# Scores two groups ahead: reordering TensorE's token loop in a fused attention and FFN layer

### What is the reference?

```python
q = jnp.einsum('bsD,Ddh->bsdh', x, Wq) + bq
k = (jnp.einsum('bsD,Ddh->bsdh', x, Wk) + bk)[..., 0]
v = (jnp.einsum('bsD,Ddh->bsdh', x, Wv) + bv)[..., 0]
scores = jnp.einsum('bsdh,bse->bsde', q, k) * scale
p = jax.nn.softmax(scores, axis=-1)
o = jnp.einsum('bsde,bse->bsd', p, v)
out = jnp.broadcast_to(o[..., None], o.shape + (n_heads,))
...
x = _layernorm(x + attn(x))
base_out = jnp.einsum('btd,od->bto', x, base_W) + base_b
h = jnp.einsum('btd,erd->bter', x, A)
lora = jnp.einsum('bter,eor->bto', h * w[..., None], B) * SCALING
x = _layernorm(x + base_out + lora)
```

### What does the change do?

TensorE's loop is cut into two functions, sgrp (the scores of a group) and ndgrp (its numerator). The scores of groups 0 and 1 are issued first; then, for each group, its numerator and the scores of the group after next. The wait of the load of qf's next quarter changes from the numerators of the quarter before (s_nd) to its scores (s_sg). The waits on s_ex, which free pE and pF, and all other engines' code stay.

```diff
@@ -316,7 +316,7 @@
                     for qq in range(4):
                         ds_fo.wait(sy, t)
-                        sy.wait_ge(s_nd.h, max(0, 16 * t + 4 * qq))
+                        sy.wait_ge(s_sg.h, max(0, 16 * t + 4 * qq))
                         rows = scr_qk[t][32 * qq:32 * qq + 32, :]
@@ -356,12 +356,10 @@
-                    for grp in range(16):
-                        gp = grp % 2
-                        ps = pE if gp == 0 else pF
+                    def sgrp(grp):
+                        ps = pE if grp % 2 == 0 else pF
                         if grp % 4 == 0:
-                            qq = grp // 4
-                            ds_fi.wait(t_, 4 * t + qq)
+                            ds_fi.wait(t_, 4 * t + grp // 4)
                         t_.wait_ge(s_ex.h, max(0, 16 * t + grp - 1))
                         last = None
                         for j in range(8):
@@ -371,6 +369,9 @@
                                              qf[0:1, tok * 128:(tok + 1) * 128],
                                              start=True, stop=True)
                         s_sg.inc(last)
+
+                    def ndgrp(grp):
+                        gp = grp % 2
                         t_.wait_ge(s_ex.h, 16 * t + grp + 1)
                         t_.wait_ge(s_vi.h, 2 + t)
                         last = None
@@ -382,6 +383,13 @@
                                              start=True, stop=True)
                         s_nd.inc(last)
+
+                    sgrp(0)
+                    sgrp(1)
+                    for grp in range(16):
+                        ndgrp(grp)
+                        if grp + 2 < 16:
+                            sgrp(grp + 2)
```

### Where does the old version spend its time?

How to read it: one execution, slowest core, us unless ns; L and a number is a source line. 1 busy time by engine, 2 the same in 40 slices (tenths; PEclk the granted TensorE clock), 3 DMA queues, 4 the chain that set the end, 5 groups by cost and what they waited for, 6 DMA issues and landing times. The chain is left out here.

```text
span 3218.4 us, 39516 instructions; the slowest of 8 cores (3182.3 to 3218.4 us)
## 1 busy us (share of the span) xinstructions
PE 1743.0 (54%) x15840; PEld 1378.8 (43%) x15840; DVE 446.4 (14%) x1189; ACT 753.3 (23%) x921; POOL 100.2 (3%) x143
## 2 busy tenths in 40 slices
PE   0221344444444444444337139999999999994000
PEld 0111233333333333333223038888888888884000
DVE  1445100000000000000010511111111111110000
ACT  1221123333333333333340100000000000001222
POOL 1000000000000000000000010000000000000000
PEclk9975555555555555555568569999999999997555
DMA  9999200000000000000002052234223422313555
GB/s 115 169 168 168 47 3 3 2 2 2 2 2 2 2 2 2 2 2 2 2 1 15 1 71 44 44 53 60 43 43 54 59 44 44 55 32 97 173 183 183
DMA packets 141869, 161.08 MB, mean 50 GB/s; under 512 B 28794, under 2 KB 129146, under 8 KB 129146
## 3 DMA queue, kind: packets, MB, share of 16 engines
q0 software_dynamic: 90816, 89.27, 20.3%
q1 hardware_dynamic: 50874, 69.28, 6.9%
HBM read 195.35 MB, written 51.38 MB: 77 GB/s over the span
## 5 line engine op out<-in xcount | busy, mean ns | idle before, releaser
L736 PE MATMUL pA<-slab,xT 128*128 128x256 bf16 x4096 | 470.8, 273 | 27.3 <-DMA bbr<-bb 27.3
L736 PE MATMUL pB<-slab,xT 128*128 128x256 bf16 x4096 | 469.4, 273 | 0.0
L736 PEld LDWEIGHTS pA<-slab,xT 128*128 128x128 bf16 x4096 | 391.0, 98 | 87.0 <-issue 27.5
L736 PEld LDWEIGHTS pB<-slab,xT 128*128 128x128 bf16 x4096 | 390.2, 98 | 58.9
L380 PE MATMUL pD<-vi,pbuf 128*128 128x2 bf16 x2048 | 90.0, 165 | 385.4 <-ACT pbuf L454 385.4
L380 PEld LDWEIGHTS pD<-vi,pbuf 128*128 128x128 bf16 x2048 | 75.8, 104 | 445.6 <-issue 445.6
L778 DVE BATCH_NORM_STATS2 bnf<-outb 128x6 f32<-128x256 bf16 x256 | 109.4, 427 | 951.9 <-ACT outb L759 951.9
L369 PE MATMUL pE<-qf 1*128 1x128 bf16 x1024 | 129.5, 302 | 195.8 <-DMA qf<-scr_qk 195.8
L454 ACT ACTIVATE pbuf<-pE 128x1024 bf16<-128x1024 f32 x128 | 130.9, 1023 | 347.5 <-PE pE L369 347.3
L369 PEld LDWEIGHTS pE<-qf 1*128 1x128 bf16 x1024 | 97.6, 134 | 201.7 <-issue 200.7
L454 ACT ACTIVATE pbuf<-pF 128x1024 bf16<-128x1024 f32 x128 | 130.9, 1023 | 219.8 <-PE pF L369 219.8
(11 more groups left out here) (129 smaller groups left out, 1463.0 us busy)
## 6 DMA issues: line engine op xcount, KB each, us to landing
wqst<-wq POOLq DMA_DIRECT2D x32, 1024.0 KB, 13.1
slab<-wt POOLq DMA_DIRECT2D x64, 512.0 KB, 7.5
y<-our SPq DMA_DIRECT2D x32, 1024.0 KB, 5.3
xrows<-x POOLq DMA_DIRECT2D x16, 1024.0 KB, 18.5
pre<-outb SPq DMA_DIRECT2D x256, 64.0 KB, 1.6
pre<-pre SPq DMA_DIRECT2D x16, 1024.0 KB, 6.9
wqkv<-wk POOLq DMA_DIRECT2D x1, 1024.0 KB, 14.1
wqkv<-wv POOLq DMA_DIRECT2D x1, 1024.0 KB, 22.4
```

The lines of the kernel that those rows point to most:

```text
L736: t_.matmul(pq[:, 0:SLABW], xT3[:, c, t * 128:(t + 1) * 128], sl3[:, c, :], start=(c == 0), stop=False)
```

### How long did it take before?

| | |
|---|---|
| time, median of 3 runs | 3223.5 us (3222.58 to 3237.26) |
| the profiled execution, its own time | 3219.97 us |
| its span, slowest core (5) | 3218.4 us |
| spans of the 8 cores | 3182.3 to 3218.4 us |
| PE / PEld / DVE / ACT busy | 1743.0 / 1378.8 / 446.4 / 753.3 us |

### Did it help?

Faster: a run takes 11.0% less time than it did.

The changed kernel takes 2872.1 us (median of 8 runs, 2862.91 to 2877.65) against 3227.85 us for the kernel before beside it: a ratio of 0.8897, 95% interval 0.888 to 0.8915, or 356 us less. The work is the same (39516 instructions both times; ACT busy 751.8 us against 753.3). The gain lies in the attention stage: from the first scores to the last it took 369.4 to 1633.7 us before and 373.2 to 1279.7 us after, 358 us less, while the FFN stage behind it kept its length (1903.0 to 2935.5 us, and 1550.0 to 2583.2 us). These are the first and last starts that the trace gives for the line of the scores and the main line of the FFN.

The account below looks back on a forecast made before the run. Turn-taking between engines, none full, was taken to bound the attention token loop. Saving 22 us in each of 16 tiles takes 355 us off 3223.5, giving 2868 us; with a little clock gain, 2860 us, range 2790 to 2905.

Parts of the forecast that it names:

- a sum of 2868 us: Attention token loop: 22 us saved per tile by 16 tiles are 355 us, taking 3223.5 to 2868 us.
- The main cause: Attention token loop: exponential, numerator and scores stop taking turns, which cost 2.74 us a group with ScalarE idle 1.72 us.
- two interleaved chains: Token loop: chains of 1.72 + 1.02 us run interleaved, giving 1.37 us a group.
- a reload that hides only part of itself: qf reload, about 2.9 us, hides only that turn's exponential and numerator; a quarter falls from 13.9 to about 8.0 us.
- a tile's loop from 54 to about 32 us: Attention stage, table load of 1.28 us included: 22 us less per tile, work between tiles unchanged.
- a higher granted clock: Token loop: 2.4 GHz at times would shorten scores to at best about 0.5 us, up to 60 us more; little expected.
- 152.3 us for twelve tiles: Attention loop: PE idle time said to be lost at qf reloads, 2.92 us at each reload.
- The slower ending: qf reloads taking 11 us in place of 2.9: 48 lose some 390 us, kernel about 3255 us; slower: 0.02.

### Why was the prediction right?

The prediction said 2860 us, 2790 to 2905, from a sum of 2868 us; 2872.1 us was measured. The sum took 355 us off the 3223.5 us known then; off the 3227.85 us that the kernel before took beside the changed one, the same 355 us give 2872.9 us.

- The main cause, as forecast, is that exponential, numerator and scores of a group (8 tokens) no longer take turns. With the three later loads of qf in each tile left out of both kernels, the order alone took the time from 3082.3 to 2750.9 us, 331 us. TensorE's wait for exponentials ahead of the numerators fell from 385.4 to 45.4 us.
- The prediction took a group from 2.74 to 1.37 us, by two interleaved chains of unchanged length. The trace shows exactly this: a chain of 2.74 us from one exponential to the next but one, and, without the later loads, 8 groups in 10.96 us. When the exponential was also made to wait for the numerator just before it, a group took 1.72 us and the kernel 2913.1 us, 41 us more. With the earlier reload alone, in the old order, it took 3137.9 us. So of the 266 us between that and the changed kernel about 225 come from moving the scores beside the other two steps, and about 41 from overlapping exponential and numerator.
- It took a quarter (four groups and a reload of qf) from 13.9 to 8.0 us, with a reload that hides only part of itself. Measured: 7.96 us, with 2.2 to 2.4 us of TensorE's idle time per reload left. The earlier reload with the old order took 83 us off (3220.8 to 3137.9) and by itself is the small part. But the new order needs it, since the scores now stand in the queue ahead of the numerator that the reload used to wait for.
- It took a tile's loop from 54 to about 32 us, and left the work between two loops as it was. Measured: 31.6 us in the tile looked at, and, over all tiles, 868.1 us of loops before and 513.0 after, 355 us less; the work between them took 398.3 and 395.6 us. Not every quarter took 8.0 us, but the differences cancel: the first of a tile takes 9.0 us, since the chains have to start, and the last 6.8 us, since no reload follows.
- It expected a little from a higher granted clock (it went from 2868 to 2860 us), and this did not come: the loop stayed at 0.50, the 1.2 GHz level. It expected no more than that little because TensorE idles over 2 us at each reload. That is not a sufficient reason: with the later loads left out TensorE was busy 10.32 of 10.96 us, and the clock was still 0.50.
- It read 152.3 us for twelve tiles as the price of the reloads. That figure also holds the wait for each tile's first load, 3.93 us in the row read, which the change does not touch; 36 later reloads of 2.92 us are 105 us. The sum did not use the 152.3 us. All 48 later reloads together cost the kernel before 138 us, measured by leaving them out.
- The slower ending needed reloads of 11 us. From the end of the fourth scores to the next scores 2.7 to 2.95 us passed in the three reloads of the tile looked at, against 2.92 us before. Nothing slowed the reload.

The Trainium skill, "TensorE: Matmul & The Clock Gate", section "What's actually happening", says that activity of TensorE releases its throttle. The trace does not bear this out for the loop, if busy time in the profile is the activity meant. Without the later loads TensorE was 94% busy at 0.50, and then at 1.00 within the work between tiles, where 128-partition matmuls of 128 and 512 columns ran (3.89 and then 4.00 of 4 us busy). In the changed kernel itself the clock was 1.00 there with less: the two stretches right behind a loop, core 3, are

```profile
858.50:862.00 3.50, 3.09 (x32) 2.68 (x30) 1.25 (x2) 2.20 (x3) 0.00 (x0) 0.57 0.02 5
862.00:866.00 4.00, 2.06 (x23) 1.30 (x20) 0.00 (x0) 2.67 (x4) 0.00 (x0) 1.00 0.00 0
```

(stretch, length, busy and count of TensorE, its weight loads, VectorE, ScalarE and GpSimd, granted clock, DMA share, GB/s).

### What carries over to other kernels?

When two engines hand small pieces back and forth, add up the turn (work and hand-offs) and compare it with each engine's own work: here 2.74 us against about 1.3 us of TensorE and 1.02 us of ScalarE. If two buffers are there already, issuing the next-but-one producer right behind each consumer can halve the turn at no cost in memory, as it did here. Then a resource that was freed by the end of the consumer must be freed by its last real reader instead. Here qf, which only the scores read, was freed by the numerators; left so, the new order would lock up, by the code. After such a change look for the next wait: here a single-buffered 16 KB load. With its 48 repeats inside the tiles left out, the kernel took 2750.9 in place of 2872.1 us, 121 us less. Two such buffers were not tried.

### What did the hardware show that was not expected?

- A loop of matmuls over one partition beside matmuls of two columns kept TensorE busy 94% of the time at a granted clock of 0.50 (1.2 GHz). Giving the scores all 128 partitions, 127 of them zeros, left it at 0.50. Whether zeros count as no activity, or the many short matmuls and weight loads keep it down, stays open; non-zero rows were not tried. Right behind that loop came matmuls of the same shape over real rows, without the two-column matmuls between them, and the clock was 0.50 in the first 3.1 us and 0.92 on average in the next 4; this leaves both causes possible.
- One partition is no cheaper than 128, and beside 128-partition numerators it cost a little: eight score matmuls took 1.01 us with 128 partitions and 1.03 us with one, yet with 128 the passage from numerator to scores was 0.08 us shorter (0.21 against 0.29) and that from scores to numerator 0.13 us (0.81 against 0.94). Whether the change of height costs this, or the low matmul by itself, was not separated. The Trainium skill, "TensorE: Matmul & The Clock Gate", section "Why this matters for your kernels", says that a matmul over 32 rows takes the time of one over 128; these rows agree for one row.
- With its scores over all 128 partitions the kernel took 2828.5 in place of 2872.1 us. The kernel before also ran 14 us faster beside it (3213.8 against 3227.85 us), so the ratios (0.88 and 0.8897, intervals apart) put the gain at some 31 us. The traces show 29: the loops of all tiles took 491.7 in place of 513.0 us, as the passages let one expect (from a quarter's first scores to its last 3.72 against 3.98 us, some 17 us over 64 quarters), and the work between them 387.5 in place of 395.6 us, which was not traced further.
